# Strips of split Q and K filled without a copy in memory

## The edit

The rows of a strip are interleaved: row 4 r + c holds part c of channel r, for c of 0 to 2. Rows with c = 3 are zero, apart from row 31, which now holds the row maxima in `Qs` and -1 in `Ks`. The columns of the weights are reordered on the chip so that one part of the split Q (128 partitions, ordered by strip, channel, plane) goes by one transfer into 32 partitions with stride 4 and four planes. Three transfers per block fill `Qs` (ScalarE's queue) and three fill `Ks` (SyncE's queue), straight from `q_hl` and `k_hl` in the max half of the block before. The row maxima go by one transfer from `mT` to row 31. The copies `q_dram`, `k_dram` and `m_dram` are gone. The score matmuls contract over 31 and 32 rows where they had 24 and 25. At the start two transfers fill the rows with c = 3 with zeros.

```diff
-            def store_hl(strips, t, src, stored):
-                for c in range(3):
-                    sp.dma_start(strips[:, 8 * c:8 * c + 8, :, :].rearrange("j r g n -> (r g) j n"),
-                                 t[:, src[c], :].bitcast(F32)).then_inc(stored, 16)
...
+        def by_strip(cols):
+            return cols.rearrange("k (j r g) -> k r g j", j=4, g=PL)
+
+        def by_row(cols):
+            return cols.rearrange("k (r g j) -> k r g j", j=4, g=PL)
+
+        def strips_of(t, side, c):
+            return t[c:P:4, side, :, :].bitcast(F32)
...
+            def load_k(b, c):
+                if c == 0:
+                    sp.wait_ge(k_split, 2 * b + 2)
+                    if b >= 2:
+                        sp.wait_ge(soft_scored, UNITS * (b - 1))
+                sp.dma_start(strips_of(Ks, b % 2, c), k_hl[:, (0, 1, 0)[c], :].bitcast(F32)).then_inc(k_in, 16)
...
-            def store_m(b, side):
+            def load_m(b, side):
                 sp.wait_ge(mT_ready, 2 * b + side + 1)
-                sp.dma_start(m_dram[side], mT[:, side, :].bitcast(F32)).then_inc(m_stored[side], 16)
-
-            def load_m(b, side):
-                sp.wait_ge(m_stored[side], 16 * b + 16)
                 planes = slice(side * PL // 2, (side + 1) * PL // 2)
-                sp.dma_start(Qs[24:P:32, b % 2, planes, :].bitcast(F32),
-                             m_dram[side].rearrange("(g j) n -> j g n", j=4)).then_inc(m_loaded[side], 16)
+                sp.dma_start(Qs[31:P:32, b % 2, planes, :].bitcast(F32), mT[:, side, :].bitcast(F32)).then_inc(m_loaded[side], 16)
...
                     if i == 1:
                         load_num(b - 1)
-                    if i == MT_STEPS[0] + 1:
-                        load_m(b, 0)
+                    if STRIPS_AT <= i < STRIPS_AT + 3:
+                        load_k(b + 1, i - STRIPS_AT)
...
-                if b + 2 < NB:
-                    store_q(b + 2)
-                    store_k(b + 2)
...
-            store_q(0)
-            store_k(0)
-            load_first_q()
+            sp.wait_ge(zeroed[0], 1)
+            for t in (Qs, Ks):
+                sp.dma_start(t[3:P:4, :, :, :].rearrange("x a g n -> x (a g n)").bitcast(F32), zero_src[0]).then_inc(zero_in, 16)
+            for c in range(3):
+                load_k(0, c)
+            sp.wait_ge(zero_in, 32)
...
-            def load_qk(b, j):
-                if j == 0:
-                    act.wait_ge(q_stored, 48 * b + 48)
-                    act.wait_ge(k_stored, 48 * b + 48)
+            def load_q(b, c):
+                if c == 0:
+                    act.wait_ge(q_split, 2 * b + 2)
                     if b >= 2:
                         act.wait_ge(soft_scored, UNITS * (b - 1))
-                for strips, src in ((Qs, q_dram), (Ks, k_dram)):
-                    act.dma_start(strips[32 * j:32 * j + 24, b % 2, :, :].bitcast(F32), src[j]).then_inc(qk_loaded, 16)
-
-            def load_first_k():
-                act.wait_ge(k_stored, 48)
-                for j in range(4):
-                    act.dma_start(Ks[32 * j:32 * j + 24, 0, :, :].bitcast(F32), k_dram[j]).then_inc(qk_loaded, 16)
+                act.dma_start(strips_of(Qs, b % 2, c), q_hl[:, (0, 0, 1)[c], :].bitcast(F32)).then_inc(q_in, 16)
...
-            load_first_k()
+            for c in range(3):
+                load_q(0, c)
             clear_first()
...
-                nc.vector.tensor_copy(wq_hi[:, :], raw[:, 0, :]).then_inc(dve_const, 1)
+                nc.vector.tensor_copy(by_strip(wq_hi[:, :]), by_row(raw[:, 0, :])).then_inc(dve_const, 1)
                 dve.wait_ge(dve_const, 3)
-                nc.vector.tensor_tensor(wq_lo[:, :], raw[:, 0, :], wq_hi[:, :].bitcast(F32), ALU.subtract)
+                nc.vector.tensor_tensor(by_strip(wq_lo[:, :]), by_row(raw[:, 0, :]), by_strip(wq_hi[:, :].bitcast(F32)), ALU.subtract)
+                nc.vector.tensor_copy(by_strip(raw[:, 10, :]), by_row(raw[:, 4, :]))
...
                 if n == max_order(b)[0]:
-                    pe.wait_ge(qk_loaded, STRIPS * (b + 1))
+                    pe.wait_ge(zero_in, 32)
+                    pe.wait_ge(q_in, STRIPS * (b + 1))
+                    pe.wait_ge(k_in, STRIPS * (b + 1))
...
-                        rows = slice(32 * (j + d), 32 * (j + d) + 24)
+                        rows = slice(32 * (j + d), 32 * (j + d) + 31)
...
-                        rows = slice(32 * (j + d), 32 * (j + d) + 25)
+                        rows = slice(32 * (j + d), 32 * (j + d) + 32)
```

More of the change, by code:

```diff
@@ L162, in dram @@
             return nc.dram_tensor(name, shape, F32).ap()
-        q_dram = dram("q_dram", [4, 24, PL, BLK + 16])[:, :, :, 0:BLK]
-        k_dram = dram("k_dram", [4, 24, PL, BLK + 16])[:, :, :, 0:BLK]
-        m_dram = dram("m_dram", [2, H // 2, BLK])
         o_dram = dram("o_dram", [HD + 1, PL, 4, BLK])
@@ L280, in build @@
         strips_set, ones_stored = sem("strips_set"), sem("ones_stored")
-        q_stored, k_stored, qk_loaded = sem("q_stored"), sem("k_stored"), sem("qk_loaded")
+        zero_in, q_in, k_in = sem("zero_in"), sem("q_in"), sem("k_in")
         max_scored, soft_scored, max_done = sem("max_scored"), sem("soft_scored"), sem("max_done")
         mT_ps_ready, mT_ready = sem("mT_ps_ready"), sem("mT_ready")
-        m_stored = [sem("m_stored0"), sem("m_stored1")]
         m_loaded = [sem("m_loaded0"), sem("m_loaded1")]
@@ L305, in build @@
         WREC_DMAS = 16 * 3
-        STRIPS = 16 * 8
+        STRIPS = 16 * 3
         LN1, MIX = 3, 5
@@ L350, in after_tile @@
                     load_w(q + WB)
-            def store_hl(strips, t, src, stored):
-                for c in range(3):
-                    sp.dma_start(strips[:, 8 * c:8 * c + 8, :, :].rearrange("j r g n -> (r g) j n"),
-                                 t[:, src[c], :].bitcast(F32)).then_inc(stored, 16)
[L357 to L368, removed]
-                for j in range(4):
-                    sp.dma_start(Qs[32 * j:32 * j + 24, 0, :, :].bitcast(F32), q_dram[j]).then_inc(qk_loaded, 16)
-            def store_m(b, side):
+            def load_k(b, c):
[5 more added lines that the diff above has]
+            def load_m(b, side):
                 sp.wait_ge(mT_ready, 2 * b + side + 1)
-                sp.dma_start(m_dram[side], mT[:, side, :].bitcast(F32)).then_inc(m_stored[side], 16)
-            def load_m(b, side):
-                sp.wait_ge(m_stored[side], 16 * b + 16)
                 planes = slice(side * PL // 2, (side + 1) * PL // 2)
-                sp.dma_start(Qs[24:P:32, b % 2, planes, :].bitcast(F32),
-                             m_dram[side].rearrange("(g j) n -> j g n", j=4)).then_inc(m_loaded[side], 16)
+                sp.dma_start(Qs[31:P:32, b % 2, planes, :].bitcast(F32), mT[:, side, :].bitcast(F32)).then_inc(m_loaded[side], 16)
             def store_o(b):
@@ L415, in max_half @@
                     for side in range(2):
-                        store_m(0, side)
                         load_m(0, side)
@@ L425, in max_half @@
                         if i == MT_STEPS[side]:
-                            store_m(b, side)
+                            load_m(b, side)
                     if i <= len(qs) - 1 or i == len(qs) == SHARE[LAST - 1]:
@@ L438, in max_half @@
                         load_r(b - 1)
-                load_m(b, 1)
             def soft_half(b):
@@ L452, in soft_half @@
                     store_out(c)
-                if b + 2 < NB:
-                    store_q(b + 2)
-                    store_k(b + 2)
                 if LAST <= b + 1 < NB:
                     for side in range(2):
-                        store_m(b + 1, side)
                         load_m(b + 1, side)
@@ L463, in _ @@
                 load_first_x(b)
-            for dst, src in ((raw[:, 0, :], wq), (raw[:, 1, :], wk), (raw[:, 4, :], wlp), (cols[:, 0:1], bq)):
-                sp.dma_start(dst, src).then_inc(w_first, 16)
+            for dst, src in ((raw[:, 0, :], wq), (raw[:, 1, :], wk), (raw[:, 4, :], wlp), (cols[:, 0:1], bq.rearrange("(r g j) o -> j r (g o)", g=PL, j=4))):
+                sp.dma_start(dst, src, allow_slow_non_contiguous=True).then_inc(w_first, 16)
             for dst, src in ((gw_sb[:, :], gate_w), (gb_bc[:, :], gate_b.partition_broadcast(P)),
@@ L471, in _ @@
             load_x(1)
-            store_q(0)
-            store_k(0)
-            load_first_q()
+            sp.wait_ge(zeroed[0], 1)
[4 more added lines that the diff above has]
+            sp.wait_ge(zero_in, 32)
             sp.wait_ge(strips_set, 1)
-            sp.dma_start(Ks[24:P:32, :, :, :].rearrange("j a g n -> j (a g n)").bitcast(F32), minus).then_inc(ones_stored, 16)
+            sp.dma_start(Ks[31:P:32, :, :, :].rearrange("j a g n -> j (a g n)").bitcast(F32), minus).then_inc(ones_stored, 16)
             sp.wait_ge(dve_const, 5)
             sp.dma_start(wrec[:, :, B2:REC], b2_rows[:, :].unsqueeze(1).broadcast_to((E, P, D))).then_inc(wrec_stored, 16)
-            store_q(1)
```

(30 more changed lines are left out.)

## The program it belongs to

```python
xn = layernorm(x)
q = (xn @ Wq + bq).reshape(b, t, 16, 8).transpose(0, 2, 1, 3)
k = ((xn @ Wk + bk) @ Wl + bl).reshape(b, t, 16, 8).transpose(0, 2, 1, 3)
v = ((xn @ Wv + bv) @ Wl + bl).reshape(b, t, 16, 8).transpose(0, 2, 1, 3)
attn = softmax(einsum('bhqd,bhkd->bhqk', q, k) / sqrt(8))
out = x + einsum('bhqk,bhkd->bhqd', attn, v).merge_heads() @ Wo + bo + moe(xn)
```

## Where the time went without the edit

| | |
|---|---|
| time, median of 3 runs | 946.5 us (945.32 to 951.3) |
| profiled execution, own time | 942.74 us |
| its span | 941.0 us |
| TensorE matmul busy | 809.3 us, 86% |
| VectorE busy | 624.5 us, 66% |
| ScalarE busy | 493.5 us, 52% |
| GpSimd busy | 363.3 us, 39% |
| TensorE busy in 300 to 800 us | 455.99 us of 500, granted clock 0.99 |
| TensorE busy in 90 to 110 us | 15.29 us of 20, granted clock 0.91 |
| first matmul on the strips | at 37.1 us |
| DMA | 159.49 MB in 109822 packets |

### Its profile

One profiled execution on the slowest core, in us unless ns is written; L12 is line 12 of the kernel. 1 busy time (PEld: TensorE's weight loads), 2 busy tenths in 40 slices (PEclk: granted clock), 3 DMA queues, 4 the chain that ended last, 5 costly groups with the idle time before them and its releaser, 6 DMA issues.

```text
span 941.0 us, 19766 instructions
## 1 busy us (share of the span) xinstructions
PE 809.3 (86%) x7149; PEld 583.5 (62%) x7149; DVE 624.5 (66%) x1238; ACT 493.5 (52%) x800; POOL 363.3 (39%) x368
## 2 busy tenths in 40 slices
PE   5678889888999899989989998998999999976874
PEld 4654675755857567675757666585775857554433
DVE  7875646866567655566656665664668877786683
ACT  4315557355665555636565564646556565632463
POOL 3274110056476002754505010103627072426754
PEclk9558999979999899999999999999999999995577
DMA  5779964846646457585655648375674857552122
GB/s 169 234 219 290 284 197 160 259 139 173 177 150 181 135 141 202 148 225 171 176 154 160 191 126 205 108 181 148 189 217 126 243 178 178 165 125 74 45 51 89
DMA packets 109822, 159.49 MB, mean 169 GB/s; under 512 B 20016, under 2 KB 60592, under 8 KB 109728
## 3 DMA queue, kind: packets, MB, share of 16 engines
q1 hardware_dynamic: 83120, 106.42, 39.3%
q10 hardware_dynamic: 18416, 35.02, 13.6%
q0 software_dynamic: 8192, 16.79, 6.3%
HBM read 94.87 MB, written 65.36 MB: 170 GB/s over the span
## 4 chain that ended last, share of the span: by engine, by line
PE 51%; DVE 18%; issue 13%; DMA 6%; POOL 5%; ACT 3%; SPq 2%; ACTq 1%; POOLq 0%; DVEq 0%
PE ab_ps L1465 14%; PE c_ps L1452 13%; PE ab_ps L1419 7%; DVE mx L1016 6%; POOL xs_dram L542 5%; PE s_ps L1406 3%; PE s_ps L1380 2%; PE ab_ps L1262 2%; DVE o_sb L1038 2%; DMA xs_dram<-prob 2%; PE ab_ps L1429 1%; PE ab_ps L1264 1%; PE ab_ps L1263 1%; PE ab_ps L1369 1%; PE c_ps L1380 1%
## 5 line engine op out<-in xcount | busy, mean ns | idle before, releaser
L728 ACT ACTIVATE prob<-s_ps 128x1024 f32<-128x1024 f32 x251 | 248.6, 1024 | 145.0 <-PE s_ps L1406 144.9
L1016 DVE TENSOR_REDUCE mx<-s_ps 128x4 f32<-128x1024 f32 x160 | 187.6, 1215 | 41.0 <-PE s_ps L1380 40.9
L721 ACT ACTIVATE h<-c_ps,w_buf 128x256 f32<-128x256 f32 x340 | 136.5, 471 | 148.5 <-PE c_ps L1452 148.3
L1452 PE MATMUL c_ps<-xgT,w_buf 128*128 128x256 f32 x680 | 168.7, 392 | 28.0 <-issue 15.8
L1465 PE MATMUL ab_ps<-w_all,h 128*128 x1360 | 176.3, 285 | 10.5 <-DVE mT L1024 5.6
L1465 PEld LDWEIGHTS ab_ps<-w_all,h 128*128 128x128 f32 x1360 | 164.6, 198 | 18.3 <-issue 16.4
L1452 PEld LDWEIGHTS c_ps<-xgT,w_buf 128*128 128x128 f32 x680 | 125.1, 194 | 50.6 <-issue 21.9
L1419 PE MATMUL ab_ps<-prob,V 128*16 128x256 f32 x2048 | 148.0, 410 | 8.1 <-ACT prob L728 3.9
L542 POOL DMA_INDIRECT xs_dram<-xn,dest x128 | 123.9, 968 | 53.7 <-issue 37.6
L558 POOL DMA_INDIRECT yg<-y_dram,dest x128 | 122.8, 959 | 42.6 <-issue 37.2
L570 POOL TENSOR_TENSOR num<-num,rden 128x512 f32<-128x512 f32 x15 | 19.1, 1271 | 292.4 <-DMA rden<-r_dram 292.4
(11 more groups left out here) (172 smaller groups left out, 864.9 us busy)
## 6 DMA issues: line engine op xcount, KB each, us to landing
w_buf<-wrec SPq DMA_DIRECT2D x85, 322.0 KB, 4.7
q_dram<-q_hl SPq DMA_DIRECT2D x48, 256.0 KB
k_dram<-k_hl SPq DMA_DIRECT2D x48, 256.0 KB, 2.7
Ks<-k_dram ACTq DMA_DIRECT2D x64, 192.0 KB
Qs<-q_dram ACTq DMA_DIRECT2D x60, 192.0 KB
xg<-xs_dram SPq DMA_DIRECT2D x85, 128.0 KB, 4.2
y_dram<-ysb SPq DMA_DIRECT2D x85, 128.0 KB
xs_dram<-yg ACTq DMA_DIRECT2D x10, 512.0 KB, 6.9
```

The costliest lines, as they stand in the source:

```text
L721: nc.scalar.activation(h[:, q % 2, c, :], c_ps[:, c // 2, c % 2 * TS:(c % 2 + 1) * TS], ACT.Gelu, bias=w_buf[:, q % WB, B1 + c:B1 + c + 1] ...
L728: nc.scalar.activation(prob[:, n % PSLOTS], soft_banks(b, n), ACT.Exp, scale=SCALE).then_inc(exp_done, 1)
L1016: nc.vector.tensor_reduce(mx[:, 2 * s:2 * s + 2, 4 * g + j:4 * g + j + 2].rearrange("p u j -> p j u"), banks.rearrange("p j (u k) -> p j u ...
L1452: last = nc.tensor.matmul(c_ps[:, c // 2, c % 2 * TS:(c % 2 + 1) * TS], w_buf[:, q % WB, c * P:(c + 1) * P], xgT[:, q % 2, :], start=True, ...
```

## On the chip

The kernel after takes 914.3 us, median of 4 runs (911.38 to 920.53), where the kernel before took 946.16 (945.32 to 951.3). The profiled execution of after was the slowest of its four and that of before (942.74 us) faster than all of its timed ones, so the two traces differ by less: 941.0 - 918.8 = 22.2 us.

A forecast was written before the change was run, and what follows sets the result against it. The prediction took TensorE to bound the kernel for most of its length, VectorE's row maxima second; gains of 1.1 + 1.4 + 2 = 4.5 us gave 942 us, range 936 to 947.

The forecast's parts named there:

- The step that failed: Middle blocks: memory copies of Q and K are off the path; removing the store and four loads moves no end, no gain.
- The start: Start of the kernel: without the round trip through memory the clearing goes out earlier; what is left of the gain lies here.
- TensorE's wait for the first gathered tiles: At the start: of the earlier clearing and sends, TensorE can take back only this wait, 1.1 us.
- its wait for the row maxima: TensorE's one wait for a transfer that the change shortens, counted as 1.4 us of gain.
- ScalarE's stand near 100 us: ScalarE stands 4.95 us until block 2's strips are stored; that falls away, 2 us of it counted for TensorE.
- the first and the last term: Of the sum 1.1 + 1.4 + 2: 1.1 us for the first gathered tiles, 2 us for ScalarE's stand near 100 us.
- The scores' additional rows: Score matmuls: row counts 24 to 31 and 25 to 32 leave their columns unchanged, so no price.
- The clearing of the slots: At the start on ScalarE: without the round trip it goes out perhaps 5 us earlier, GpSimd's sends with it.
- The rival: K fills queue behind y stores on SyncE, delaying next block's scores: 1 us in 14 blocks, 956 us; no separate chance given.

## Afterwards

### Why the prediction was wrong

The prediction was 942 us, with a range of 936 to 947; the kernel took 914.3 against 946.2 us.

**The main cause.** In the middle blocks of the kernel before, the loads of the Q and K strips crowded the experts' weights on the DMA engines, so that the weights landed late. Eight loads per block, each into 24 adjacent partitions and all in ScalarE's queue, ran in the half block in which the weights were needed. In one such half the packets took 0.99 of the engines' time at 213 GB/s, against 0.83 at 255 GB/s in the kernel after. TensorE stood 15.8 us in all for late weights, and each of these 14 waits ends 0.09 us after a part of a load of weights has landed; the kernel after stands 0.8 us. Over six blocks of the middle, at a granted clock of 0.99 to 1.00, a load of weights took 5.6 us to land (median; longest 8.6) and the blocks 330.9 us; in the kernel after it took 3.6 us (longest 4.5) and the blocks 312.6.

Two runs put the cause on the loads' shape and queue. In one, the kernel after had its strips sent through memory again, all in ScalarE's queue as in the kernel before, but with wide loads (three into 32 spaced partitions): the wait was 3.1 us, the landing 3.3 us (longest 6.5) and the six blocks took 315.4 us. In the other, the kernel before had only K's narrow loads moved to SyncE's queue, behind the weights: 7.3 us, 4.1 us (longest 7.2) and 319.9 us. Giving the kernel before a fifth weight buffer left the landing as late as it was (5.1 us, longest 9.8) but took the wait away, and the kernel took 0.989 of its time.

**The step that failed: "in the blocks of the middle the copies in memory are off the path. Taking away the store and four loads empties queues there and moves no end."** Its first half holds: with the copies put back behind wide loads, at 91.20 MB read from memory against 69.18, the kernel took 915.7 us, inside the range of the kernel after (911.4 to 920.5). The second half failed: it put the middle at nothing, and the middle gave 18.4 us in those six blocks. The step looked only at who waits for the strips. Nobody did, but the strips' loads made another transfer late, the weights. The trace had the sign: the second longest wait of TensorE, 15.8 us before the experts' first matmuls, was without a name, and the step passed over it as no transfer's wait. It also counted too little: a block of the middle has six stores and eight loads of Q and K, not a store and four loads, and the change replaces the loads by six rather than dropping them.

**The start came about as forecast, in part by luck.** It was to give 1.1 us (TensorE's wait for the first gathered tiles), 1.4 us (its wait for the row maxima) and 2 us (ScalarE's stand near 100 us), 4.5 us in all, and the soft half of block 1 began 4.8 us earlier. The three waits did go: the 1.1 us, the 1.4 us, and 2.4 us in which TensorE had waited for ScalarE's copies of gathered tokens behind that stand. But the 1.4 us lay at 309 us, not in the start, and 1.1 of the 4.8 us were there at the first matmul on the strips (36.0 against 37.1 us), which the sum did not have. The stretch that holds the first and the last term, from the soft half of block 0 to that of block 1, took 63.4 us instead of 67.1. The scores' additional rows cost nothing, as said: in the six blocks of the middle a score matmul took 327.9 and 321.7 ns (max half, soft half), against 328.0 and 321.4 before. The clearing of the slots went out 5.05 us earlier, as said, and ended 8.1 us earlier.

**The rival did not come.** K's fills behind the y stores in SyncE's queue were to cost 1 us in each of 14 blocks, 956 us. The kernel after has no wait of TensorE for a K fill.

**What was a good guess at a cause and is none.** SyncE stood 36.1 us for the copy of the row maxima in the kernel before. With that copy alone put back it stood 38.7 us, and the kernel took 916.8 us. With the stores of Q and K alone put back it took 916.1 us.

**What stays open.** The medians differ by 32 us and the two traces by 22.2, of which 18.4 come in the six blocks and 0.2 are there when block 4 ends its max half: the start's lead was lost in blocks 1 to 4, where the trace of after has the lower granted clock (0.88 against 0.93). The three variants of the kernel after (row maxima by memory, strips by memory with wide loads, stores added) took 21.9 to 23.1 us less than the kernel before measured beside them (938.7 us), so 32 us is probably more than the change is worth. Why the kernel before varies so was not traced; the mean granted clock does not order its runs (949.0 us at 0.938, 933.8 us at 0.921).

Why narrow loads are slow is seen in part. The Trainium skill (DMA: Bandwidth & Descriptors, "Why a DMA increments its semaphore by 16 and not by 1") says that a transfer uses the largest number of engines up to 16 that divides both sides' slowest dimensions, which is 12 for 24 partitions and 16 for the wide form. The trace agrees: taking 56 narrow loads of 192 KB out of ScalarE's queue took 6048 packets out (18416 - 12368), 108 each, which are 96 pieces of 2 KB and 12 packets more, each of 4 bytes in the trace; 42 wide loads of 256 KB added to it brought 6048 packets (17972 - 11924), 144 each, 128 pieces and 16 more. The Trainium skill (SBUF — State Buffer, "Door 1: The DMA port swizzle") has 16 ports with 8 partitions each, by which, counted from its table, 24 adjacent partitions reach 6 ports and partitions with stride 4 all 16. Both would make narrow loads slower, as the 129 against 107 ns for a piece of 2 KB are; no run here counts ports, or changes the spacing and keeps the number of engines.

### What to carry to other kernels

A transfer that nobody waits for can still set the time: see which other transfers share the DMA engines with it, and take full engines at a low rate as a sign that one of them may be badly shaped. When a wait has no name in the profile, read in the program which semaphores stand there before calling it harmless; one more buffer on the suspect is a cheap way to show it. Try a load that fills 32 spaced partitions where one fills 24 adjacent ones, and try bulk loads behind the transfer whose landing time counts, in its own queue, rather than beside it in a second one; here either took most of the wait or half of it away.

### What the runs showed of the hardware

**A short stop can cost twice.** After a wait of 3.12 us for weights in the kernel before, TensorE's granted clock was 0.58 in the next three microseconds:

```profile
574.00:577.00 3.00, 0.22 (x2) 0.03 (x1) 1.31 (x2) 0.00 (x0) 0.00 (x0) 1.00 1.03 230
577.00:580.00 3.00, 2.66 (x7) 2.13 (x8) 0.00 (x0) 0.64 (x2) 0.00 (x0) 0.58 1.00 218
```

The eight matmuls behind it took 3.61 us, against 1.89 for the same eight without a stop. It is not a rule of this trace: behind a wait of 3.06 us in a later block (at 637.41 us) they took 1.96. In the run of the kernel before with a fifth weight buffer a wait of 1.84 us for the row maxima, ending at 522.13 us, was followed by 13.7 us at a granted clock of 0.50, the lower of the two levels (1.2 GHz):

```profile
524.20:537.90 13.70, 13.70 (x103) 8.69 (x105) 6.35 (x8) 5.74 (x7) 2.27 (x2) 0.50 0.36 107
```

**The same bytes moved between two queues change another transfer.** With K's narrow loads in SyncE's queue, behind the weights, TensorE waited 7.3 us for weights, against 15.8 with them in ScalarE's queue. The loads were also issued later there, so queue and moment are not told apart. The Trainium skill (DMA: Bandwidth & Descriptors, "Queues, rings and completion order") says that each engine takes turns between the queues that have work for it; by that, bytes in a second queue would delay a load at once, and bytes behind it in its own queue would not. The two traces agree in direction; the turns themselves are not seen in them.
